# A state space step with ScalarE's weight passes in its first half and the first transposes inside the x projection

## The edit

ScalarE's three passes over weights (scaling the output weights, their high part, the high part of the next input weights) move from behind both halves of the loop to behind its first half. On TensorE, the transposes of the first half of x move from ahead of the x projection's first half to behind the first three of its twelve matmuls, so that they write their own bank in the middle of the accumulation into the projection's bank. No instruction is added or dropped.

```
--- ScalarE, step
+                    def weights():
+                        act.wait_ge(raw_out_sem[i], (g * 4 + k) * 16 + 16)
+                        carry(act)
+                        nc.scalar.activation(raw_out[i][:, :], raw_out[i][:, :], ACT.Copy, scale=col(n, C_NORM)).then_inc(wo_hi, 1)
+                        act.wait_ge(wo_hi, n * 2 + 1)
+                        carry(act)
+                        high(woh[:, at(ch), :].rearrange("p a n -> p (a n)"), raw_out[i][:, :], wo_hi)
+                        if left(n, 2):
+                            act.wait_ge(raw_in_sem[i], (g * 4 + k) * 16 + 32)
+                            high(wih[i][:, :, :], raw_in[i][:, :, :], wi_hi)
+
                     for half in range(2):
                         ring_d.wait_taken(act, n * 2 + half)
                         nc.scalar.activation(decay[:, half], decay[:, half], ACT.Exp).then_inc(decayed, 1)
                         if left(n, 1):
                             act.wait_ge(xs_ready, n * 2 + half + 1)
                             tap(x_place(g, ch, half), half, col(n + 1, C_TAP + 3), col(n + 1, C_BIAS))
-                    (the same passes stood here)
+                        if half == 0:
+                            weights()
--- TensorE
-                def project(ring, use, half, high, low):
+                def project(ring, use, half, high, low, between=None):
 
                     bank = ring.to_fill(pe, use, half)
                     toks = slice(half * H, (half + 1) * H)
-                    split_products(nc, bank[:, :], [(high[:, k], low[:, k]) for k in range(KT)],
-                                   [(xh[:, k, toks], xl[:, k, toks]) for k in range(KT)]).then_inc(ring.filled, 1)
+                    left, right = ([(a[:, k], b[:, k]) for k in range(KT)] for a, b in ((high, low), (xh[:, :, toks], xl[:, :, toks])))
+                    if between:
+                        split_products(nc, bank[:, :], left[:1], right[:1], last=False)
+                        between()
+                        split_products(nc, bank[:, :], left[1:], right[1:], first=False).then_inc(ring.filled, 1)
+                    else:
+                        split_products(nc, bank[:, :], left, right).then_inc(ring.filled, 1)
...
                     pe.wait_ge(diff_in, n * 64 + 64)
                     differences(0)
-                    turn_x(0)
                     if left(n, 1):
                         pe.wait_ge(wi_lo, n + 2)
-                        project_x(x_place(g, ch, 0)[1], 0, 1 - i)
+                        project_x(x_place(g, ch, 0)[1], 0, 1 - i, lambda: turn_x(0))
+                    else:
+                        turn_x(0)
                     turn_x(1)
                     differences(1)
```

More of the change, by code:

```diff
@@ L1463, in _, with project_x @@
             def _(pe):
-                def project(ring, use, half, high, low):
+                def project(ring, use, half, high, low, between=None):
                     bank = ring.to_fill(pe, use, half)
                     toks = slice(half * H, (half + 1) * H)
-                    split_products(nc, bank[:, :], [(high[:, k], low[:, k]) for k in range(KT)],
-                                   [(xh[:, k, toks], xl[:, k, toks]) for k in range(KT)]).then_inc(ring.filled, 1)
+                    left, right = ([(a[:, k], b[:, k]) for k in range(KT)] for a, b in ((high, low), (xh[:, :, toks], xl[:, :, toks])))
[5 more added lines that the diff above has]
+                        split_products(nc, bank[:, :], left, right).then_inc(ring.filled, 1)
                 def project_gate(use, half, i):
                     project(ring_g, use, half, wih[i][:, :, 0:P], wil[i][:, :, 0:P])
-                def project_x(use, half, i):
-                    project(ring_x, use, half, wih[i][:, :, P:], wil[i][:, :, P:])
+                def project_x(use, half, i, between=None):
+                    project(ring_x, use, half, wih[i][:, :, P:], wil[i][:, :, P:], between)
                 def project_bc(place, u):
```

## The computation

```
proj = hidden @ in_proj_w.T                      # gate 8192, x 8192, B 1024, C 1024, dt 128
gate, xBC, dt = split(proj)
xBC = silu(causal_conv_4_taps(xBC) + conv_b)
x, Bm, Cm = split(xBC)
dt = clip(softplus(dt + dt_bias)); cs = cumsum(dt * A)
scores = (Cm @ Bm.T) * tril(exp(cs_l - cs_s))    # for each sequence and head
y = scores @ (x * dt) + x * D
yg = y * silu(gate)
yg = yg * rsqrt(mean(yg ** 2 over a group) + eps) * norm_w
out = yg @ out_proj_w.T
```

## Baseline

| | before |
|---|---|
| time, median of 3 runs | 2388.34 us |
| time of the profiled execution | 2388.33 us |
| its span | 2386.6 us |
| TensorE matmuls, busy | 2231.8 us (94%) |
| VectorE, busy | 1570.7 us (66%) |
| ScalarE, busy | 1180.7 us (49%) |
| GpSimd, busy | 824.5 us (35%) |
| mean granted TensorE clock | 0.972 |

### Profiler output for the unedited kernel

The page is one execution under the profiler, slowest core; times in us unless marked ns, Lnnn a source line. Parts: engine busy times, 40 slices in busy tenths (PEclk is TensorE's granted clock), DMA queues, the critical chain, the costliest instruction groups (busy, mean ns, idle before and its releaser), DMA issues. The chain is left out here.

```text
span 2386.6 us, 40167 instructions
## 1 busy us (share of the span) xinstructions
PE 2231.8 (94%) x12992; PEld 1788.4 (75%) x12992; DVE 1570.7 (66%) x2358; ACT 1180.7 (49%) x1703; POOL 824.5 (35%) x583
## 2 busy tenths in 40 slices
PE   7999877899999999999999999999997799999987
PEld 6777665677777777777777777877876678777766
DVE  5445667776676676676686587577585555656567
ACT  4444423664564464464465465465374255445441
POOL 0000022573473474374375275275175100000001
PEclk9999888999999999999999999999998899999988
DMA  3000101111011011011011011011010200010000
GB/s 124 9 18 0 33 26 67 47 54 36 28 54 36 27 54 36 27 54 36 21 47 49 14 54 49 14 54 41 14 46 6 92 1 10 0 40 0 1 1 36
DMA packets 39421, 80.96 MB, mean 34 GB/s; under 512 B 8712, under 2 KB 10376, under 8 KB 39368
## 3 DMA queue, kind: packets, MB, share of 16 engines
q1 hardware_dynamic: 39288, 80.01, 10.0%
q0 software_dynamic: 80, 0.26, 0.0%
HBM read 77.37 MB, written 2.88 MB: 34 GB/s over the span
## 5 line engine op out<-in xcount | busy, mean ns | idle before, releaser
L1304 DVE SCALAR_TENSOR_TENSOR m_conv<-m_x,m_par,m_conv 128x508 f32<-128x508 f32 (+2 forms) x384 | 284.1, 740 | 25.8 <-ACT m_conv L1176 3.9
L1390 DVE TENSOR_TENSOR m_decay<-m_decay,m_cb 128x1024 f32<-128x1024 f32 x128 | 197.9, 1546 | 122.1 <-ACT m_decay L1241 122.1
L1241 ACT ACTIVATE m_decay<-m_decay 128x1024 f32<-128x1024 f32 x128 | 135.8, 1061 | 280.0 <-DVE m_decay L1399 279.3
L222 PE MATMUL m_x<-m_x_high,m_wih 128*128 128x512 f32 x512 | 214.7, 419 | 21.4 <-POOL m_wil L1122 16.8
L1149 POOL TENSOR_TENSOR m_yg<-m_yg,m_gate 128x512 f32 (+1 forms) x128 | 220.6, 1723 | 1.5 <-DVE m_yg L1409 1.5
L1418 DVE TENSOR_TENSOR m_ygl<-m_yg,m_ygh 128x512 fp32r<-128x512 f32 x128 | 88.9, 695 | 180.2 <-ACT m_ygh L1169 179.4
L222 PE MATMUL m_y<-m_woh,m_ygh 128*128 128x512 f32 x512 | 202.5, 396 | 2.0 <-DVE m_ygl L1418 1.4
L222 PE MATMUL m_x<-m_x_high,m_wil 128*128 128x512 f32 x512 | 201.6, 394 | 0.0
L222 PE MATMUL m_x<-m_x_low,m_wih 128*128 128x512 f32 x512 | 200.4, 391 | 0.0
L222 PE MATMUL m_y<-m_wol,m_ygh 128*128 128x512 f32 x512 | 199.9, 390 | 0.0
L222 PE MATMUL m_y<-m_woh,m_ygl 128*128 128x512 f32 x512 | 199.9, 390 | 0.0
(11 more groups left out here) (369 smaller groups left out, 5242.9 us busy)
## 6 DMA issues: line engine op xcount, KB each, us to landing
m_raw_in<-in_w_chunks SPq DMA_DIRECT2D x64, 512.0 KB, 3.4
m_raw_out<-in_w_out SPq DMA_DIRECT2D x64, 256.0 KB, 3.5
a_raw<-in_w_attn SPq DMA_DIRECT2D x4, 1024.0 KB, 9.5
m_raw_bc<-in_w_bc SPq DMA_DIRECT2D x8, 512.0 KB, 4.4
a_xin<-in_x SPq DMA_DIRECT2D x4, 512.0 KB, 3.5
res<-in_x SPq DMA_DIRECT2D x1, 2048.0 KB, 17.7
l_cin<-in_ctx SPq DMA_DIRECT2D x8, 256.0 KB, 2.7
m_diff_s<-cs_parts SPq DMA_DIRECT2D x128, 6.0 KB
```

Of the source, the lines that this page charges most:

```text
L222: ins = nc.tensor.matmul(out, a, b, start=first and k == 0 and m == 0, stop=last and k == n - 1 and m == 2)
L1241: nc.scalar.activation(decay[:, half], decay[:, half], ACT.Exp).then_inc(decayed, 1)
L1304: ins = nc.vector.scalar_tensor_tensor(out=acc[:, :, d:], in0=bank[:, :, :P - d], scalar=taps(TAPS - 1 - d), in1=acc[:, :, d:], op0=ALU.mu ...
L1390: nc.vector.tensor_tensor(decay[:, half], decay[:, half], cb[:, 4 * half:4 * half + 4, :].rearrange("p b l -> p (b l)").unsqueeze(1) .to_b ...
```

## Measured

The kernel now needs 1.7% less time.

The change makes the kernel faster: 2348.41 us (median of four runs, 2345.94 to 2351.53) against 2388.47 us for the kernel before, a ratio of 0.9831 (95% interval 0.9813 to 0.9848), 40 us less. The profiled execution took 2350.0 us, its span is 2348.3 us and its mean granted TensorE clock 0.972, as before.

What follows compares the result with a forecast made beforehand. The prediction took TensorE to bound the kernel: 0.34 + 0.12 = 0.46 us saved a step, 29 us over 63 steps, taken as 26 us, giving 2362 us, 8 times in 10 between 2351 and 2375.

Steps and rivals of the forecast that it cites:

- TensorE bounds the kernel here: TensorE sets the time and within a step stops almost only at the border, 1.51 us before the first x matmul.
- GpSimd waiting for ScalarE: GpSimd idles 3.30 us until ScalarE has written the high output weights, so the low input weights come late.
- The passes fit into ScalarE's idle time, and the wait for the low input weights goes: ScalarE's passes, about 2.6 us, fit its 4.17 us idle time; GpSimd subtracts some 3 us earlier; 0.34 us goes.
- 0.34 us of waiting for the low input weights + 0.12 us until the transposes = 0.46 us a step: TensorE's two idle times at the step border, both expected to go: 29 us over 63 steps, taken as 26 us.
- 1.05 us of work and hand-overs: From decay exponents to first x matmul on TensorE, two operations and hand-overs stay, about 1.05 in place of 1.51 us.
- The transposes' new place removes the wait for their bank: Behind three x matmuls the transposes come about 0.7 us later, with their bank free by then; 0.12 us goes.
- VectorE is slowed by GpSimd's subtractions and TensorE waits for it: Second mask and convolution slow, TensorE waits at its transposes: 0.2 us lost a step, 2401 us; chance of slower 0.04.

## Looking back

### Why the direction was right and the size was not

**The main cause.** The kernel went from 2388.47 to 2348.41 us because the step before the change was not set by TensorE. It was set by a chain that closed on itself through three engines: GpSimd subtracted the low weights and gated (7.41 us), VectorE's mask stood still until GpSimd's squares were done (1.01 us from their end to the next op), and convolution, clamp, second exponential, tap and two output weight passes led back to GpSimd (7.06 us): 15.48 us, a step of 15.49. The change took the two passes and ScalarE's late release of GpSimd out of this chain, and TensorE, whose own work takes 14.7 to 14.8 us, became the limit: 14.77 us. Moving the passes alone gave 2350.3 us beside 2348.4 us for the full change. With a quarter of the gate projection left out (1.36 us a step less for TensorE) the kernel before kept its step of 15.47 us wherever the granted clock held, while the kernel after went from 14.77 to 14.26 us a step and to 2303.7 us.

**"TensorE bounds the kernel here": wrong.** TensorE was busy nearly all the time, but with a wait in every step. With a wait in every step, TensorE's own work doesn't fill the step, and here the chain of the three other engines was as long as the step without it. The forecast named a link of that chain, GpSimd waiting for ScalarE, and treated it as a delay on TensorE's way. The direction came out right because the change shortened the same link.

**"The passes fit into ScalarE's idle time, and the wait for the low input weights goes": right.** The second exponential still waited 1.91 us for VectorE afterwards, and no x matmul waited.

**"0.34 us of waiting for the low input weights + 0.12 us until the transposes = 0.46 us a step": the term that was mis-sized.** The step lost 0.72 us; with the weight passes moved alone it lost 0.77. The forecast took the idle times that stand before the rows, and assumed that 1.05 us of work and hand-overs would stay. With the passes moved alone 0.73 us stayed: 0.32 us from the exponents to the transposes (0.52 before) and 0.41 us from the transposes to the x projection (0.99 before). Matmuls overlap, so the next one starts 0.25 us before the row of the transposes ends, and a wait costs that overlap as well as the idle time shown. The number of steps wasn't at fault: the 26 us that the forecast kept of 63 x 0.46 us are about 56 such steps, and there are 56 intervals from step to step inside the groups, which lost 37.7 us. Comparing the two step lengths, the chain's and TensorE's own, gives the gain without any row's idle time.

**"The transposes' new place removes the wait for their bank": not needed.** With the passes moved and the transposes left in their place no transpose or x matmul had idle time before its row either, and the step was 14.72 us; with them inside the x projection it was 14.77. Without the passes' move the new place did harm: 2398.3 us, because the x projection reached ScalarE's tap 0.46 us later and the convolution then waited for the tap.

**"VectorE is slowed by GpSimd's subtractions and TensorE waits for it", the way to a slower kernel: half right.** The second mask did grow, from 1.23 to 1.38 us, held by the end of the output weights' subtraction, and the input weights' subtraction from 2.38 to 3.39 us; the convolution behind the second mask took 2.29 us as before. (The first mask grew as well, from 1.97 to 2.32 us, but by GpSimd's squares.) VectorE still waited 0.42 us for TensorE at the output, so the growth was free. With the input weights put first on both engines the kernel took 2358.0 us; with their pass on ScalarE moved into the first half besides, their subtraction held the second mask (2.46 us) and cost most of that gain: 2378.8 us.

### What to carry to other kernels

When the busiest engine waits once in every turn of a loop, look for a chain that comes back to its own start without that engine, and add it up; what a shorter chain can bring is at most the difference between that chain and the engine's own work per turn, and the idle time printed before the engine's rows is not its measure (here 0.46 us printed, 0.72 us gained). Check each op in the chain for time spent waiting inside its own row: a VectorE op over two SBUF tensors next to a busy GpSimd stretches to fit, and so makes a chain look closed that isn't the one that counts. Taking a little work from the suspected engine, before and after, tells who sets the pace; here it left the step at 15.47 us before (where the granted clock held) and brought 45 us after. Read the steps and not only the total, for the total of the kernel before even rose, by 25 us.

### What the runs showed of the hardware

- VectorE's mask ended 1.08 to 1.09 us after the GpSimd op that was under way when it started, in all six cases read, whether that left 0.24 or 1.38 us to wait. Moving one ScalarE pass of 1.05 us, so that GpSimd's subtraction of 2.40 us started just ahead of the second mask, moved the kernel by 21 us (2357.98 to 2378.79 us) with the same instructions.
- A wait of 1.49 us by TensorE in the kernel before with a quarter of the gate projection left out was followed by 3.7 us at a mean granted clock of 0.57, so mostly at the lower of the two levels, 1.2 GHz; another wait of 1.49 us (ended at 902.09) was followed by 1.00. Less work for TensorE made that kernel 25 us slower: 28 of its 56 steps took 16.6 to 16.8 us in place of 15.5. In the kernel after, cut in the same way, TensorE waited 0.72 to 0.79 us in a step, and the granted clock stayed at 1.00 from 600 to 1400 us.
- ScalarE's table loads took 1.28 us, and the next activation started at once: in the kernel before the load at 1024.42 was followed by the exponential at 1025.71.
